# Silu in the expert layers instead of the tanh form, the square roots of both sequences ahead of the first exponential, and a new order of the work

**Trace summary.** One profiled execution on the slowest core, in us unless ns is written; L12 is line 12 of the kernel. 1 busy time (PEld: TensorE's weight loads), 2 busy tenths in 40 slices (PEclk: granted clock), 3 DMA queues, 4 the chain that ended last, 5 costly groups with the idle time before them and its releaser, 6 DMA issues.

```text
span 141.6 us, 3289 instructions; the slowest of 8 cores (136.5 to 141.6 us)
## 1 busy us (share of the span) xinstructions
PE 126.7 (89%) x1115; PEld 93.7 (66%) x1115; DVE 104.4 (74%) x356; ACT 90.1 (64%) x202; POOL 44.5 (31%) x72
## 2 busy tenths in 40 slices
PE   6969945999999999999998789788699999999992
PEld 2325611456467999989885446534366699999991
DVE  3399957066548998899989991598763689889941
ACT  4023699767894887297724877761679868648750
POOL 8743222942050022025501322244514285220000
PEclk9999985569999999999999959999959999999999
DMA  3479800000000000000000000000000000000101
GB/s 124 123 219 203 283 22 0 5 0 0 5 0 0 7 0 0 2 5 0 0 0 5 2 0 0 0 5 0 0 0 9 0 5 0 0 0 5 38 1 37
DMA packets 1968, 3.91 MB, mean 28 GB/s; under 512 B 160, under 2 KB 1184, under 8 KB 1952
## 3 DMA queue, kind: packets, MB, share of 16 engines
q1 hardware_dynamic: 1664, 3.09, 7.9%
q10 hardware_dynamic: 288, 0.61, 1.5%
HBM read 3.44 MB, written 0.26 MB: 26 GB/s over the span
## 4 chain that ended last, share of the span: by engine, by line
PE 72%; ACT 11%; DVE 6%; DMA 4%; issue 4%; SPq 0%; DVEq 0%
PE psum L672 12%; PE psum L600 11%; PE psum L652 6%; PE psum L654 6%; PE psum L653 6%; PE psum L662 6%; ACT probs L746 6%; PE psum L587 5%; PE psum L539 5%; DMA x<-in_x 4%; PE psum L508 3%; PE psum L533 3%; DVE qs L981 2%; PE psum L611 2%; PE psum L630 2%
## 5 line engine op out<-in xcount | busy, mean ns | idle before, releaser
L746 ACT ACTIVATE probs<-psum 128x1024 f32<-128x1024 f32 x32 | 31.2, 1027 | 7.2 <-PE psum L587 7.0
L767 ACT ACTIVATE probs<-psum,half_gates 128x128 f32<-128x128 f32 x72 | 21.7, 375 | 7.7 <-PE psum L654 4.4
L652 PE MATMUL psum<-w_hi,x_hi 128*128 128x256 f32 x72 | 22.5, 312 | 0.0
L981 DVE TENSOR_REDUCE qs<-psum 128x4 fp32r<-128x1024 f32 x16 | 19.0, 1220 | 3.2 <-PE psum L567 3.2
L508 PE MATMUL psum<-warm 128*128 128x512 bf16 x51 | 17.7, 455 | 4.0 <-ACT probs L746 1.8
L1160 DVE SCALAR_TENSOR_TENSOR probs<-probs,half_squares,psum 128x128 f32<-128x128 f32 x72 | 20.9, 341 | 0.4
L672 PE MATMUL psum<-w,probs 128*128 128x128 f32 x144 | 20.2, 277 | 0.0
L654 PE MATMUL psum<-w_hi,x_lo 128*128 128x256 f32 x72 | 20.1, 280 | 0.0
L653 PE MATMUL psum<-w_lo,x_hi 128*128 128x256 f32 x72 | 20.1, 279 | 0.0
L809 POOL TENSOR_TENSOR rstd<-vare,minus_half 128x2 f32<-128x2 f32 x8 | 5.7, 709 | 41.5 <-DVE vare L913 41.5
L672 PEld LDWEIGHTS psum<-w,probs 128*128 128x128 f32 x144 | 17.9, 191 | 0.2
(11 more groups left out here) (119 smaller groups left out, 216.7 us busy)
## 6 DMA issues: line engine op xcount, KB each, us to landing
w<-in_w SPq DMA_DIRECT2D x3, 576.0 KB, 7.9
late<-in_late SPq DMA_DIRECT2D x1, 776.0 KB, 9.7
small<-in_small ACTq DMA_DIRECT2D x1, 344.0 KB, 5.5
front<-in_front ACTq DMA_DIRECT2D x1, 256.0 KB, 3.0
x<-in_x SPq DMA_DIRECT2D x2, 128.0 KB, 4.6
out<-x SPq DMA_DIRECT2D x2, 128.0 KB, 1.9
```

What stands on the lines that cost most here:

```text
L652: pe.matmul(to_c, x_hi_c, hi, start=True, stop=False)
L746: act.activation(probs[s][:, 2 * (g % 4):2 * (g % 4) + 2, :, :].rearrange("p j c s -> p (j c s)"), banks(("scores", layer, s, g // 2), g % ...
L767: ins = act.activation(to[:, c, :], of[:, c, :], ACT.Tanh, scale=half_gates[s][:, c, e:e + 1])
L981: dve.tensor_reduce(to.bitcast(F32R), banks(("maxima", layer, s, i // 2), i % 2).rearrange("p (r q t) -> p r q t", r=2, q=2), AX.X, ALU.ma ...
```

**Starting point.**

| what | value |
| --- | --- |
| time, median of 3 runs | 143.79 us (143.78 to 144.07) |
| profiled execution: time, span of its slowest core | 143.44 us, 141.6 us |
| spans of the 8 cores | 136.5 to 141.6 us |
| TensorE busy, weight loads busy | 126.7 us (89%), 93.7 us (66%) |
| VectorE, ScalarE, GpSimd busy | 104.4 us (74%), 90.1 us (64%), 44.5 us (31%) |

**Reference program.**

```python
x = x + attn_a(layernorm(x)); x = x + ffn(layernorm(x))
x = x + attn_b(layernorm(x)); x = x + ffn(layernorm(x))

# attn_a: 16 heads of 8
q, k = rms_norm(q, qn_w), rms_norm(k, kn_w)        # xf / sqrt(mean(xf * xf) + 1e-6) * w
attn = softmax(q @ k.T / sqrt(8));  out = (attn @ v) @ Wproj.T + bproj
# attn_b: 16 heads of 8 in 8 pairs, rotary tables on q and k
diff = probs[:, :, 0] - lam * probs[:, :, 1];  attn = diff @ v   # then an RMS norm per head, and @ Wo.T
# ffn: 8 routed experts, the best 2 for each token, and a shared one
scores = softmax(xt @ gate_w.T);  top_scores, sel = top_k(scores, 2)
h = silu(xe @ w1[e]) * (xe @ w3[e]);  out += h @ w2[e]            # xe = gate * xt
```

**Change tried.** The experts' activation becomes one Silu on ScalarE with the full gate as its scale, and VectorE multiplies its output by the gated second product; the `raised` pass and the squares of the gates are gone. All four root steps stand ahead of the first exponential. One-element activations stand where ScalarE goes over to another function (`to_silu` in F and H, `to_exp` in B). The gate exponential of sequence 1 becomes a power of e on GpSimd. All order times, the PSUM banks and the filler matmuls are new.

```diff
@@ PLAN, layer A (order times of sequence 0, of sequence 1) @@
-        "lam_exp": ((57.57,), ()),
-        "root": ((10.40, 10.69), (15.96, 17.96)),
-        "exps": ((16.15, 17.05, 18.15, 19.05, 19.96, 20.86, 21.82, 22.72),
-                   (25.40, 26.30, 27.32, 28.49, 29.78, 30.69, 32.38, 33.28)),
+        "lam_exp": ((24.93,), ()),
+        "root": ((10.79, 11.25), (15.05, 15.24)),
+        "exps": ((17.21, 18.11, 19.02, 19.92, 21.31, 22.21, 23.12, 24.02),
+                   (25.68, 26.58, 28.43, 30.08, 31.00, 31.90, 33.59, 34.50)),
...
@@ PLAN, layer F @@
-        "gate_exp": ((34.74,), (46.61,)),
-        "squares": ((36.26,), (50.70,)),
-        "tanh": ((34.81, 36.46, 37.48, 38.67, 39.59, 40.70, 41.40, 42.33, 45.03),
-                   (47.00, 50.90, 51.44, 52.51, 53.05, 55.95, 56.49, 57.03, 59.23)),
-        "raised": ((36.34, 37.36, 38.21, 39.58, 40.78, 41.83, 43.08, 43.48, 46.20),
-                   (48.15, 51.57, 52.54, 53.18, 54.55, 56.62, 57.16, 59.04, 60.41)),
+        "to_silu": ((37.25,), ()),
+        "gate_exp": ((35.88,), ()),
+        "gate_pow": ((), (47.43,)),
+        "silu": ((37.31, 38.70, 39.24, 40.04, 40.85, 42.10, 42.99, 45.95, 46.99),
+                   (49.29, 52.96, 53.50, 54.57, 55.11, 57.31, 58.55, 59.26, 60.06)),
...
@@ PLAN, layer B @@
-        "maxima": ((61.81, 64.64, 67.60, 71.06), (79.47, 82.46, 85.13, 89.00)),
-        "scores": ((70.37, 72.93, 76.43, 80.45), (88.20, 90.85, 94.19, 96.17)),
-        "exps": ((70.91, 71.81, 73.47, 74.37, 76.96, 77.87, 80.98, 81.89),
-                   (88.73, 89.64, 91.38, 92.29, 94.83, 95.74, 96.91, 97.81)),
+        "to_exp": ((71.75,), ()),
+        "maxima": ((65.58, 67.74, 70.07, 73.87), (80.52, 83.84, 87.35, 90.68)),
+        "scores": ((73.04, 75.78, 79.31, 81.87), (89.32, 91.88, 95.09, 97.54)),
+        "exps": ((73.57, 74.47, 76.37, 77.28, 79.84, 80.75, 82.40, 83.31),
+                   (89.86, 90.76, 92.42, 94.87, 95.78, 96.68, 98.38, 99.29)),
...
@@ PLAN, layer H @@
-        "gate_exp": ((98.72,), (113.50,)),
-        "tanh": ((98.78, 100.84, 101.99, 102.91, 103.62, 104.55, 105.35, 107.58, 109.58),
-                   (113.83, 115.04, 115.58, 116.12, 116.93, 117.47, 118.98, 119.52, 120.80)),
+        "to_silu": ((101.85,), ()),
+        "gate_exp": ((100.22,), ()),
+        "gate_pow": ((), (114.50,)),
+        "silu": ((102.18, 102.72, 103.83, 104.75, 105.94, 107.32, 108.12, 110.89, 112.80),
+                   (114.91, 118.44, 119.25, 119.79, 120.33, 121.13, 121.67, 122.21, 123.55)),
...
@@ IDLE @@
 IDLE = {
-    ("x_turn", "A", 0, 0): 2, ("x_turn", "A", 1, 0): 2, ("project", "A", 1, 0): 4, ("k_turn", "A", 0, 0): 7,
-    ("k_turn", "A", 0, 1): 1, ("scores", "A", 0, 0): 1, ("q_turn", "A", 0, 1): 1, ("scores", "A", 0, 1): 1,
-    ("values", "A", 0, 0): 1, ("hid_turn", "F", 1, 4): 1, ("maxima", "B", 0, 1): 1, ("x_turn", "B", 1, 0): 3,
-    ("project", "B", 1, 0): 1, ("scores", "B", 0, 0): 1, ("q_turn", "B", 1, 0): 1, ("maxima", "B", 1, 0): 1,
-    ("o_turn", "B", 0, 1): 1, ("m_turn", "B", 1, 0): 3, ("scores", "B", 1, 0): 3, ("a_turn", "B", 0, 0): 2,
-    ("values", "B", 1, 0): 1,
+    ("x_turn", "A", 0, 0): 2, ("project", "A", 0, 0): 1, ("x_turn", "A", 1, 0): 2, ("project", "A", 1, 0): 5,
+    ("k_turn", "A", 0, 0): 4, ("k_turn", "A", 0, 1): 1, ("q_turn", "A", 0, 0): 1, ("scores", "A", 0, 0): 1,
+    ("scores", "A", 0, 1): 3, ("k_turn", "A", 1, 0): 1, ("maxima", "B", 0, 0): 1, ("x_turn", "B", 1, 0): 1,
+    ("maxima", "B", 0, 1): 1, ("project", "B", 1, 0): 1, ("maxima", "B", 0, 2): 1, ("m_turn", "B", 0, 0): 2,
+    ("scores", "B", 0, 0): 3, ("maxima", "B", 0, 3): 1, ("k_turn", "B", 1, 0): 2, ("q_turn", "B", 1, 0): 1,
+    ("maxima", "B", 1, 0): 2, ("scores", "B", 1, 0): 5, ("maxima", "B", 1, 3): 1, ("out_project", "B", 0, 0): 1,
+    ("values", "B", 1, 1): 1, ("scores", "B", 1, 3): 1,
 }
...
+        base_e = sb("base_e", [P, CHUNKS * E])
         minus_half, tiny = sb("minus_half", [P, 16]), sb("tiny", [P, 64])
@@ -402,10 +403,10 @@
                             each("masks", [P, 2, CHUNKS, E]))
         power, total, share = (each("power", [P, CHUNKS, E]), each("total", [P, CHUNKS]),
                                       each("share", [P, CHUNKS]))
-        half_gates, half_squares = each("half_gates", [P, CHUNKS, NE]), each("half_squares", [P, CHUNKS, NE])
-
-        th, raised, hid, hid_t = ([t[:].rearrange("p a b c -> p (a b c)")[:, n * RING * SEQ:(n + 1) * RING * SEQ].rearrange(
-            "p (r t) -> p r t", r=RING) for t in probs] for n in range(4))
+        gates = each("gates", [P, CHUNKS, NE])
+
+        silu_of, hid, hid_t = ([t[:].rearrange("p a b c -> p (a b c)")[:, n * RING * SEQ:(n + 1) * RING * SEQ].rearrange(
+            "p (r t) -> p r t", r=RING) for t in probs] for n in range(3))
         psum = ctx.enter_context(nc.psum_tensor("psum", [P, 4096], F32))
...
@@ -691,7 +692,7 @@
                 for name in ("front", "small"):
                     act.dma_start(packed[name][:], d[name]).then_inc(loaded[name], 16)
-                act.wait_ge(filled, 2)
+                act.wait_ge(filled, 3)
                 act.activation(tiny[:, 60:61], rms_eps[:], ACT.Sqrt)
                 def xt_keep(layer, s, i):
@@ -750,22 +751,30 @@
                     act.wait_ge(*atr_mm.upto(layer, s))
                     act.activation(at[s][:], banks(("a_turn", layer, s, 0))[:, 0:SEQ], ACT.Copy).then_inc(at_sb.of(s), 1)
+                def to_exp(layer, s, i):
+
+                    act.activation(tiny[:, 61:62], rms_eps[:], ACT.Exp)
+
+                def to_silu(layer, s, i):
+
+                    act.activation(tiny[:, 62:63], rms_eps[:], ACT.Silu)
+
                 def gate_exp(layer, s, i):
                     act.wait_ge(*shift_sb.upto(layer, s))
                     act.activation(power[s][:], shifted[s][:], ACT.Exp).then_inc(pow_sb.of(s), 1)
-                def tanh(layer, s, e):
+                def silu(layer, s, e):
                     act.wait_ge(*h_mm.upto(layer, s, e + 1))
                     of = banks(("up", layer, s, e)).rearrange("p (c i d) -> p i c d", c=CHUNKS, i=2)[:, 0]
-                    to = th[s][:, e % RING, :].rearrange("p (c d) -> p c d", c=CHUNKS)
+                    to = silu_of[s][:, e % RING, :].rearrange("p (c d) -> p c d", c=CHUNKS)
                     if e >= RING:
-                        act.wait_ge(*u_sb.upto(layer, s, e - RING + 1))
+                        act.wait_ge(*hid_sb.upto(layer, s, e - RING + 1))
                     act.wait_ge(*(gates_sb if e else rstd_sb).upto(layer, s))
                     for c in range(CHUNKS):
-                        ins = act.activation(to[:, c, :], of[:, c, :], ACT.Tanh, scale=half_gates[s][:, c, e:e + 1])
-                    ins.then_inc(th_sb.of(s), 1)
+                        ins = act.activation(to[:, c, :], of[:, c, :], ACT.Silu, scale=gates[s][:, c, e:e + 1])
+                    ins.then_inc(act_sb.of(s), 1)
                 def hid_keep(layer, s, e):
                     act.wait_ge(*ht_mm.upto(layer, s, e + 1))
@@ -782,7 +791,8 @@
...
             def _(pool):
                 pool.memset(minus_half[:], -0.5).then_inc(filled, 1)
                 pool.memset(rms_eps[:], RMS_EPS_A).then_inc(filled, 1)
-                pool.wait_ge(filled, 2)
+                pool.memset(base_e[:], float(np.e)).then_inc(filled, 1)
+                pool.wait_ge(filled, 3)
                 def fill_k(layer, s, i):
@@ -810,10 +821,7 @@
                     if layer in "FH":
                         pool.wait_ge(*rstd_sb.upto(layer, s, 1))
-                        pool.tensor_scalar(half_gates[s][:, :, 0], rstd[s][:], 0.5, None, ALU.mult).then_inc(rstd_sb.of(s), 1)
-                        pool.wait_ge(*rstd_sb.upto(layer, s, 2))
-                        pool.tensor_tensor(half_squares[s][:, :, 0], half_gates[s][:, :, 0], rstd[s][:], ALU.mult
-                                           ).then_inc(rstd_sb.of(s), 1)
+                        pool.tensor_copy(gates[s][:, :, 0], rstd[s][:]).then_inc(rstd_sb.of(s), 1)
                 def bias(layer, s, i):
@@ -868,6 +876,12 @@
                                        head_inv[s][:, p, :].rearrange("p (c h) -> p c h", c=CHUNKS).unsqueeze(3).broadcast_to(
                                            [P, CHUNKS, GROUPS, WIDE]), ALU.mult).then_inc(an_sb.of(s), 1)
+                def gate_pow(layer, s, i):
+
+                    pool.wait_ge(*shift_sb.upto(layer, s))
+                    pool.tensor_tensor(power[s][:], base_e[:].rearrange("p (c e) -> p c e", e=E), shifted[s][:], ALU.pow
+                                       ).then_inc(pow_sb.of(s), 1)
+
                 def low(layer, s, i):
                     pool.wait_ge(*xt_sb.upto(layer, s))
@@ -880,7 +894,7 @@
                     pool.tensor_tensor(w13_lo[:, :, n, :], (w1, w3)[n], w13_hi[:, :, n, :], ALU.subtract).then_inc(w_lo_ready, 1)
...
@@ -1122,15 +1136,8 @@
                     dve.wait_ge(*gates_sb.upto(layer, s, 1))
```

(178 more changed lines are left out.)

153 lines of the change are left out of this document (23 added, 130 removed), and 106 rows, old and new, of the table ROOM.

**Predicted.** Bound by ScalarE's root-to-exponential handover in the first attention layer and TensorE's weight loads in the expert layers; 2.9 - 1.0 + 0.9 + 0.7 - 0.9 = 2.6 us saved, 143.8 to 141.2 us, range 138.6 to 143.9.

**After the run.** Change in run time: -3.8%.

The kernel after takes 137.94 us (median of 4 runs, 137.66 to 138.02), the kernel before 143.78 us (4 runs, 142.12 to 144.07); the ratio is 0.9621, with a 95% interval of 0.9532 to 0.971. A run in which the cores of one die were over 1% slower than those of the other at a lower clock, or which lay over 1.5% above the fastest of its kernel, is left out of all comparisons.

A forecast was written before the change was run, and what follows sets the result against it.

The forecast's parts named there:

- the handover in layer A: Layer A, ScalarE: table load, root and second load after two exponentials take 2.9 us on the path, to be removed.
- less about 1.0 us because both sequences' roots now precede the first exponential: Layer A: about 1.0 us deducted from the 2.9 us saved, for roots standing ahead of the first exponential.
- 0.9 us for the clock: Layer A: a shorter TensorE gap removes part of the half-clock stretch, saving 0.9 us.
- 0.7 saved and 0.9 added: Expert layers: about 0.7 us saved by dropping the raised pass, 0.9 us exposed from three added table loads.
- the weight loads leave only 0.7 us in each dense stretch: Expert layers: TensorE's weight loads bind, so removing 14.3 us of raised pass on VectorE saves only about 0.7 us.
- the added loads and the power: Three table loads of 1.28 us, 0.9 us exposed; sequence 1's gate power on GpSimd, 3.3 us, covered by sequence 0's experts.
- The strongest way to the other side: Differential attention layer: gaps of 2 us, clock drop; expert loads exposed 2.6 us, layer A saves 1.9; 145.5 us; slower 0.12.

**Why the forecast had the direction right and the size wrong.**

**The main cause.** The gain of 5.8 us (143.78 to 137.94) has one large part: the last square root of layer A no longer stands between two exponentials on ScalarE. With that root put back into the new kernel alone, the time rose from 137.94 to 141.69 us; and with that root and the sums that it reads put ahead in the old kernel, by two order times and nothing else, it fell from 143.4 to 139.75 us. So 3.7 us, about two thirds, are this (by the ratio, 0.977 against 0.962 for the whole change, three fifths; the intervals are wide, 0.968 to 0.987 and 0.953 to 0.971). In the new kernel, 2.8 us of it are the chain on ScalarE and 0.9 us go with the granted clock. The other 2 us came, as far as the traces show, with the clock of layer B, which the fillers hold up. Behind layer A, a core whose clock does not fall there needs 99.7 us after and 99.1 before, so Silu and the new order bring nothing by themselves; the slowest core needs 2.0 us less, as its clock no longer falls in layer B. Each of the two without the other cost more: Silu in the old order took 145.3 us, the tanh form in the new order 148.2.

**Right: where the chain is.** The forecast put the handover in layer A on the path. Load, root and load took 1.28 + 0.32 + 1.28 = 2.9 us before, and between cores whose clock never fell, putting the root back into the new kernel cost 2.8 us of span (137.35 against 134.55, medians). The Trainium skill, "ScalarE: Activation LUTs", section "What ACT_TABLE_LOAD costs", gives about 1283 ns for the load and a drain of about 1380 ns for every switch. The traces agree with the first (1.28 us in every row). The drain is not to be seen: with the root put back, the exponentials end at 19.07 us, the load starts at 19.09 and the root at 20.38, so a switch costs 1.3 us here, and the measurement decides.

**Wrong: "less about 1.0 us because both sequences' roots now precede the first exponential".** This step failed: the forecast left 1.9 us of the 2.9 for layer A, and the new kernel got all 2.9 at the little disturbed cores. To stand ahead of the first exponential costs the root little more than its own 0.3 us: the exponential starts at 17.3 us with it and at 16.9 without it (medians), and that is inside the 2.8 us. Against the old kernel it even starts earlier, at the slowest cores at 17.62 us instead of 18.60: VectorE begins the copies of the projection of sequence 1 at 13.0 us instead of 14.3, and ScalarE's squares and roots follow on them. The forecast moved the root in thought and left what feeds it in place. In the old order its 1.9 us were about right: with the root and its sums ahead, layer A ended at 32.5 and 32.8 us at the two cores whose clock did not fall there, against 34.7 to 34.9 in the old kernel. With the root alone moved, ScalarE waited 1.2 us for the sums, the first exponential came at 19.84 us, and the ratio to before was 1.001: there the deduction was too small.

**Wrong: 0.9 us for the clock.** This term was the furthest off: the mechanism was right, but the term came from no row and stood for layer A alone, and layer B was left out. The slowest of eight cores sets the time, and of the old kernel's cores some had 17 us at half and others 4; so the end moved by more than a little disturbed core did: 2.3 us between the least disturbed cores, 5.4 us between the slowest. The 3.1 us between the two stand where the forecast had 0.9: 0.5 us of them in layer A (it ends 3.4 us earlier at the slowest cores, 2.9 at the least disturbed), 2.6 behind it. The 2.3 us are the 2.9 of layer A less 0.6 behind it, where the forecast had 1.9 and, from 0.7 saved and 0.9 added, a loss of 0.2. The fillers show the clock's share: fifteen filler matmuls in TensorE's waits of layer A of the old kernel, with all loads in place, took away every half-clock stretch there and about 1.8 us (ratio 0.988, interval 0.979 to 0.996). In the profiled execution of the old kernel the clock fell in layer B at 82 us at six of the eight cores, and at 102 us at the two slowest; in the new kernel it does not fall there; one fall at the end of layer A is left at two cores, and the slowest of them has 2.0 us more of span than the least disturbed core. That the clock stays up in layer B is the work of the fillers: without the 25 of layer B the new kernel took 141.6 us or more, every core with 10 to 17 us at half. The two levels, 1.2 and 2.4 GHz, are also what the Trainium skill states in "TensorE: Matmul & The Clock Gate", "Part 1: The HAM clock gate"; every stretch in these records is at full or at half.

**Half right: "the weight loads leave only 0.7 us in each dense stretch".** They did go from 14.3 to 14.9 of 15 us, about what the forecast allowed. But the inference that the raised pass on VectorE is therefore worth 0.7 us does not hold for a new order. In the new order with the tanh form TensorE waited about 5 us for the hidden products, and each expert layer took 4 to 5 us longer. There the pass stood directly ahead of the step that reads it, and an order made for it was not tried, so this is no measure of what the pass costs at best. In the old order nothing was gained without it: Silu there left layer F unchanged (25.45 against 25.28 us), though that stretch also holds a new wait of 1.6 us for a gate power, which may hide a gain. What a pass is worth depends on the order that it stands in.

**Right in kind: the added loads and the power.** Silu in the old order was slower by 1.9 us (ratio 1.013, interval 1.003 to 1.023), so the form by itself costs more than it brings there. VectorE waited 4.2 us for the powers of GpSimd, which took 2.9 us each against an estimate of 3.3. In the new order the reader of the powers stands later. How much of the three loads is exposed in the new kernel was not measured apart.

**The strongest way to the other side** was gaps and a falling clock in layer B. The gaps came: from the residual of F's sequence 1 to that of B's sequence 1 a little disturbed core needs 47.4 us instead of 44.7. Layer F gives 2.0 us of it back: from the residual of A's sequence 1 to that of F's it needs 23.25 us instead of 25.28. But TensorE's waits in layer B are filled and the clock stays up, so that the slowest core needs 47.4 us for the same stretch after and 47.1 before.

**What to carry to other kernels.**

When a step is moved ahead to save a table load, look at what feeds it on the other engines and move that too: here the root alone brought nothing, root and sums 3.7 us of 143.4. Read the granted clock of all cores before pricing a change: where the cores of one program differ by 5 us, the slowest core's half-clock stretches are a cost of their own, and a filler matmul in a wait is cheap against them. Do not price a removed pass by the slack of the old order when the order changes as well.

**What the runs showed of the hardware that was not expected.**

- Switching ScalarE's function cost the 1.28 us of the load and no visible drain: the next activation started 1.29 to 1.30 us after the load did.
- Falls of the clock depended on the core for one and the same program: in layer A of one execution of the old kernel the eight cores spent 3.4, 6.8 or 10.2 us at half, and with the root and its sums ahead 0, 3.4 or 6.8 us. The 3.4 us at half from 19.9 us on at its least disturbed core cost nothing to be seen: layer A ended there at 34.74 us, and at 34.77 at a core that was kept at full clock by fillers.
- A power of 16 elements a partition took 2.9 us on GpSimd, one of 8 took 1.65: less than in proportion. An estimate from the two is 0.4 us plus 0.16 us for each element; one of 2 elements took 0.70 to 0.71 us, which fits it. ScalarE's exponential of the same 16 took 0.22 to 0.28 us.
